# Macaron layer with routed experts: reordering the instruction streams of one attention step

## What was changed

On ScalarE, the first half of the exponentials follows the normalisation directly, and behind it come the copy of the turned input (aT) and then the copies of the previous sequence's output; the copy of the tags moves behind these, and the second half of the exponentials goes ahead of the experts' normalisation. On VectorE, the gates' arithmetic moves from ahead of the maximum and subtraction to behind them. On TensorE, the first two projections go ahead of the far token's values, and three of the four key projections go ahead of the router's transposes. On GpSimd, the two pairs of fetches and the two pairs of scatters change places.

```diff
 # GpSimd
-                if 0 <= i - 3:
-                    scatter(1, i - 3, 1 - par(i, odd), 0, LATE)
+                if 0 < i + 3 < B:
+                    gather(i + 3, 0)
                 if finish:
                     pool.wait_ge(ob_done, i)
                     nc.gpsimd.tensor_tensor(ahead[:, :], ...).then_inc(dd_done, 1)
-                if 0 <= i - 3:
-                    scatter(1, i - 3, 1 - par(i, odd), LATE, 4)
+                if 0 < i + 3 < B:
+                    gather(i + 3, 1)
                 if finish:
                     merge(i - 1, 1 - par(i, odd))
...
-                if 0 < i + 3 < B:
-                    gather(i + 3, 0)
+                if 0 <= i - 3:
+                    scatter(1, i - 3, 1 - par(i, odd), 0, LATE)
                 if project:
...
-                if 0 < i + 3 < B:
-                    gather(i + 3, 1)
+                if 0 <= i - 3:
+                    scatter(1, i - 3, 1 - par(i, odd), LATE, 4)
 # ScalarE
                 b = i + 1
-                if 0 <= i - 3:
-                    tag_rows(i - 3, 1 - par(i, odd))
...
                 if project:
                     norm_attention(b)
+                if middle:
+                    weights(i, 0)
+                if project:
+                    act.wait_ge(aT_full, b + 1)
+                    nc.scalar.copy(aT[:, WIN:WIN + S], pj[0][:, 0:S]).then_inc(aT_done, 1)
                 if finish:
                     act.wait_ge(o_full, i)
                     nc.scalar.copy(o_sb[:, :], ob[:, 0:MT_AT + NM]).then_inc(ob_done, 1)
                     act.wait_ge(p0T_full, i)
                     nc.scalar.copy(g_pT[:, :, :], ...).then_inc(p0T_done, 1)
-                if project:
-                    act.wait_ge(aT_full, b + 1)
-                    nc.scalar.copy(aT[:, WIN:WIN + S], pj[0][:, 0:S]).then_inc(aT_done, 1)
-                if middle:
-                    weights(i, 0)
+                if 0 <= i - 3:
+                    tag_rows(i - 3, 1 - par(i, odd))
...
+                if middle:
+                    weights(i, 1)
                 if route:
                     norm_experts(i - 2, par(i, odd))
-                if middle:
-                    weights(i, 1)
 # VectorE
                     norms(i, par(i, odd), project, route)
-                if 0 <= i - 3:
-                    gates(1, i - 3, 1 - par(i, odd))
...
                 if middle:
                     softmax_in(i)
+                if 0 <= i - 3:
+                    gates(1, i - 3, 1 - par(i, odd))
+                if middle:
                     if finish:
                         dve.wait_ge(o_full, i)
                     turn_weights(i, 0)
 # TensorE
+                if project:
+                    project_slots(b, (1, 2), middle, route)
                 if finish:
                     far_values(i - 1, 1 - par(i, odd))
                 if project:
-                    project_slots(b, (1, 2), middle, route)
+                    project_slots(b, range(3, 6), middle, route)
                 if route:
                     pe.wait_ge(sub_done, 2 * (i + 1) if middle else 2 * B)
                     route_t(1, i - 2, par(i, odd))
                 if project:
-                    project_slots(b, range(3, 7), middle, route)
+                    project_slots(b, range(6, 7), middle, route)
```

## The program it belongs to

```python
x = x + 0.5 * ffn(layernorm(x))
x = x + attn(layernorm(x))
x = x + 0.5 * ffn(layernorm(x))

def ffn(xt):                      # 8 experts, hidden 512, top 2
    logits = xt @ Wr + br
    gate = softmax(logits of the two largest, -inf elsewhere)
    h = relu(einsum('td,edh->teh', xt, W1) + b1)
    y = einsum('teh,ehd->ted', h, W2) + b2
    return einsum('ted,te->td', y, gate)

def attn(x):                      # 16 heads of 8
    q, k, v = x @ Wq.T, x @ Wk.T, x @ Wv.T
    # key t is seen by query s if |s - t| <= 16, or s == 0, or t == 0
    attn = softmax(where(mask, q @ k.T * 8 ** -0.5, -inf))
    return (attn @ v) @ Wo.T
```

## Where the time went without the edit

| what | before |
|---|---|
| median of 3 runs | 700.75 us (700.42 to 703.11) |
| the profiled execution's own time | 703.83 us |
| span of the profile | 702.1 us |
| busy TensorE, VectorE, GpSimd, ScalarE | 79%, 76%, 57%, 47% of the span |
| transposes of the exponentials (VectorE, line 1073), first and last start | 229.3 and 513.2 us |
| one attention step, 405.27 to 423.52 us (start of line 1568 to its next start) | 18.25 us |

### One profiled run, no edit

One profiled execution on the slowest core, in us unless ns is written; L12 is line 12 of the kernel. 1 busy time (PEld: TensorE's weight loads), 2 busy tenths in 40 slices (PEclk: granted clock), 3 DMA queues, 4 the chain that ended last, 5 costly groups with the idle time before them and its releaser, 6 DMA issues.

```text
span 702.1 us, 25589 instructions
## 1 busy us (share of the span) xinstructions
PE 555.6 (79%) x9812; PEld 461.5 (66%) x9828; DVE 535.8 (76%) x1576; ACT 331.0 (47%) x821; POOL 401.0 (57%) x667
## 2 busy tenths in 40 slices
PE   2676899999926988888888888888866989999900
PEld 2445689999924766666667766666754879888800
DVE  6899777777725788899878999878864887777734
ACT  1232344554504556666666666645633545455400
POOL 3477777840127355777777777664553667665610
PEclk9986899999967899999999999999977999999965
DMA  7621364332211000111101101110001254333166
GB/s 217 182 62 50 107 179 124 90 90 87 77 37 32 18 18 18 33 34 33 33 25 31 33 28 33 33 30 14 16 17 51 75 141 116 93 81 90 58 180 191
DMA packets 65946, 50.12 MB, mean 71 GB/s; under 512 B 7996, under 2 KB 59452, under 8 KB 65830
## 3 DMA queue, kind: packets, MB, share of 16 engines
q1 hardware_dynamic: 57190, 30.70, 16.1%
q0 software_dynamic: 8640, 17.78, 7.9%
HBM read 25.28 MB, written 23.15 MB: 69 GB/s over the span
## 4 chain that ended last, share of the span: by engine, by line
PE 49%; DVE 29%; issue 6%; POOL 5%; ACT 4%; DMA 3%; SPq 3%; POOLq 0%; DVEq 0%; ACTq 0%
PE psum L1622 7%; PE psum L1722 5%; PE psum L1762 5%; DVE w1f L1073 5%; PE psum L1724 5%; PE psum L1723 5%; PE psum L1763 5%; PE psum L1761 5%; DVE krow L1103 3%; DVE qrow L1103 2%; PE psum L1711 2%; ACT w1f L819 2%; PE psum L1592 2%; DMA xn<-result_rows 2%; PE psum L1568 1%
## 5 line engine op out<-in xcount | busy, mean ns | idle before, releaser
L1351 DVE SCALAR_TENSOR_TENSOR rl<-psum,rh 128x512 f16<-128x512 f32 x156 | 104.6, 690 | 39.4 <-ACT rh L910 39.4
L1762 PE MATMUL psum<-w2l,rh 128*128 x624 | 115.7, 219 | 0.1
L1763 PE MATMUL psum<-w2h,rl 128*128 x624 | 115.7, 219 | 0.0
L1761 PE MATMUL psum<-w2h,rh 128*128 x624 | 113.1, 219 | 0.0
L910 ACT ACTIVATE rh<-psum 128x512 f16<-128x512 f32 x156 | 93.2, 597 | 40.1 <-PE psum L1724 35.4
L717 POOL DMA_INDIRECT result_rows<-ysb,y_row x78 | 74.8, 959 | 46.1 <-DVE ysb L1370 31.5
L1722 PE MATMUL psum<-gh,w1h 128*128 128x256 f16 x312 | 86.9, 279 | 5.7 <-DVE gl L1346 3.5
L1723 PE MATMUL psum<-gl,w1h 128*128 128x256 f16 x312 | 86.4, 277 | 0.0
L1724 PE MATMUL psum<-gh,w1l 128*128 128x256 f16 x312 | 86.4, 277 | 0.0
L670 POOL DMA_INDIRECT xn<-expert_rows,y_at_i x64 | 62.5, 977 | 31.4 <-DMA expert_rows<-ysb 16.4
L659 POOL DMA_INDIRECT first_rows<-xn,slot_i x64 | 62.8, 981 | 28.7 <-issue 18.9
(11 more groups left out here) (271 smaller groups left out, 1353.8 us busy)
## 6 DMA issues: line engine op xcount, KB each, us to landing
xg<-dispatch_rows SPq DMA_DIRECT2D x39, 130.0 KB
xg<-first_rows SPq DMA_DIRECT2D x39, 128.0 KB
expert_rows<-ysb SPq DMA_DIRECT2D x39, 128.0 KB
xn<-result_rows SPq DMA_DIRECT2D x32, 128.0 KB, 2.8
xres<-in_L_attn_x_dram SPq DMA_DIRECT2D x4, 512.0 KB, 6.2
w1f<-in_L_ffn_W_dram SPq DMA_DIRECT2D x1, 2048.0 KB, 9.2
out_dram<-xres SPq DMA_DIRECT2D x4, 512.0 KB, 3.5
result_rows<-ysb,y_row POOLq DMA_INDIRECT x78
```

Source lines behind the costliest of these rows:

```text
L1351: nc.vector.scalar_tensor_tensor(out=rl[:, u, 2 * h:2 * h + 2, :].rearrange("p j s -> p (j s)"), in0=z[2 * u + h], scalar=0.0, in1=rh[:, u ...
L1761: nc.tensor.matmul(o, rh[:, u, j, a], wh, start=False, stop=False)
L1762: nc.tensor.matmul(o, rh[:, u, j, a], wl, start=False, stop=False)
L1763: last = nc.tensor.matmul(o, rl[:, u, j, a], wh, start=False, stop=(j == HC - 1))
```

## Measured

The edit hardly moved the run time (-0.47%).

| what | before | after |
|---|---|---|
| median of 19 runs each | 700.42 us | 697.17 us |
| ratio after to before, 95% interval | | 0.9953 (0.9939 to 0.9968) |
| the profiled execution's own time | 703.83 us | 696.19 us |
| span of the profile | 702.1 us | 694.5 us |
| busy TensorE, VectorE, GpSimd, ScalarE | 79%, 76%, 57%, 47% | 80%, 78%, 58%, 48% |

The kernel became 3.3 us faster, 0.47%, where 8 us were forecast. The two profiled executions lie 7.6 us apart, more than the medians.

What follows compares the result with a forecast made beforehand. VectorE was taken to set the pace in the attention stage, waiting at the first transpose for ScalarE's exponentials. Sixteen steps at about 0.5 us give 8 us, to 692.5 us, range 685 to 699.5.

Steps and rivals of the forecast that it cites:

- GpSimd's queue keeps its length and has slack, so I give the swap nothing.: GpSimd in the attention stage: exchanging fetches and scatters was given no gain or loss.
- The rival, late small exponentials and late key copies that cost 0.6 us a step: ScalarE, attention steps: output copy delays small exponentials, router's transposes hold key copies; 16 steps, 710 us; slower by over 0.5%: 0.08.
- VectorE's wait for the first exponentials is the gain: First transpose, attention stage: VectorE's waits for ScalarE, 28.0 us in 16 steps, 1.75 us each, the most to win.
- Half a microsecond a step: Attention stage: sixteen steps each gain about 0.5 us, 8 us in all.
- 0.45 were forecast: VectorE's work after the small exponentials, at 416.00 in the step shown: starts 0.45 us earlier, after a 0.3 us wait.
- Steps in which TensorE is late gain 0.7 to 1 us: Attention steps where TensorE delivers the previous output late: exponentials no longer held behind it, 0.7 to 1 us gained.

## Looking back

### Why the prediction was wrong

**The main cause.** The attention steps won about what was forecast, and the scatters of the last attention step, which GpSimd's exchange of fetches and scatters moved behind the merge of the output, took about half of it or more back. With the last step's gates, tags and scatters alone put back in their old places, the kernel took 0.9877 of the time of before (0.9838 to 0.9916); with the change as it is, 0.9953 (0.9939 to 0.9968). That is 8.6 us less against 3.3, so the last step lost 5.3 us by these ratios. By the medians it is 6.9 against 3.3 us, so 3.6 lost, and the traces show 4.2. The first loads of the second expert block wait for the scatters of the last attention step. These used to go out ahead of the merge, and the loads were hidden behind the routing of that step. Now they go out behind the merge, and the first expert matmul comes 22.15 us after the step's opening reduction (of the far token's scores, line 1145, now 1146) instead of 17.92. The gates and tags, put back with them, are not what held them: in the changed kernel's trace the tags were ready 4.5 us ahead of the first scatter.

**"GpSimd's queue keeps its length and has slack, so I give the swap nothing."** This is the step that failed. It is true inside the stage: the exchange alone left the undisturbed step (at the full clock, with no late values) unchanged at 18.2 us. It is false for the last step, where there is no fetch left to change places with, so the scatters only become later, and where another stage waits for them. The exchange alone made the kernel of before slower (1.0031, 1.0003 to 1.0059), and the time from the last step's opening reduction to the first expert matmul went to 21.15 us.

**The rival, late small exponentials and late key copies that cost 0.6 us a step: half of it occurred, and it did not set the time.** In an undisturbed step the small exponentials ended 9.43 us after the opening reduction, against 9.41 before, so they were not late. ScalarE's copies of the keys were: behind the router's turned input on ScalarE they began after 12.84 us (376.03 in a step opened at 363.19) instead of 12.24 (418.15, opened at 405.91). VectorE did not wait for them, and the step became shorter. Before:

```profile
418.15 1.35 ACT L802 CAST hi_k<-psum 128x288 f16<-128x288 f32 x4
```

After:

```profile
372.36 0.26 ACT L788 ACTIVATE ee<-dd 128x64 f32<-128x64 f32 x1
...
376.03 1.41 ACT L802 CAST hi_k<-psum 128x288 f16<-128x288 f32 x4
```

**VectorE's wait for the first exponentials is the gain: right.** At the first transpose it waited 28.0 us over the stage, and this fell to 2.3 (1.9 behind TensorE and 0.4 behind ScalarE). With the exponentials and the copy of aT alone moved back behind the output's copies, the wait stood at 25.0 us and the kernel took 708.44 us, against 702.81 before the change on the same chip. The exponentials and that copy were moved together; with the copy alone moved back the wait stayed away (0.4 us behind ScalarE), so it is the exponentials' place that removes it.

**Half a microsecond a step: right as a mean, wrong for the ordinary step.** In an undisturbed step VectorE reached its first work on the small exponentials (the shares, line 1087) 9.46 us after the reduction that opens the step (363.19 to 372.65), against 10.09 before (405.91 to 416.00). That is 0.63 us earlier, and 0.45 were forecast. The rest of the step then took 8.49 us instead of 8.15, so that 0.29 us was left of it (18.24 to 17.95). The timeline shows where that went, first one line of before, then the changed kernel:

```profile
417.03 0.27 DVE L1128 TENSOR_TENSOR g_out<-psum,headrow 16x128 f32<-16x128 f32 x1
```

```profile
369.97 1.04 ACT L819 ACTIVATE w1f<-w1f 128x1024 f32<-128x1024 f32 x1
...
370.92 0.35 ACT L773 COPY aT<-psum 128x256 f32<-128x256 f32 x1
...
371.14 1.25 DVE L1073 STREAM_TRANSPOSE w1f<-w1f 128x1024 f32<-128x1024 f32 x1
...
371.32 1.99 PE L1655 MATMUL psum<-aT,wqr 128*128 128x256 f32 x8 [0.71 <-ACT aT L773]
...
372.65 0.21 DVE L1087 TENSOR_TENSOR al<-o_sb,ee 128x32 f32<-128x32 f32 x1 [0.26 <-ACT ee L788]
...
373.25 0.61 PE L1643 MATMUL psum<-vp,g_pT 128*16 128x128 f32 x4
...
373.89 0.28 DVE L1129 TENSOR_TENSOR g_out<-psum,headrow 16x128 f32<-16x128 f32 x1
...
380.53 0.17 DVE L1224 TENSOR_TENSOR places<-psum,taken 128x16 f32<-128x16 f32 x1 [0.28 <-PE psum L1705]
```

VectorE is delayed twice, both times behind TensorE. First, TensorE's projections (line 1655) now stand ahead of the far token's values (line 1643) and idle 0.71 us for the copy of aT, which follows the exponentials on ScalarE. They start hardly later than before, 8.13 us after the opening reduction instead of 8.03, but the far token's values, which filled that gap, now come behind them. They end at 373.86, and VectorE's work on them starts 1.24 us after line 1087 instead of 1.03. Second, at line 1224 VectorE waits 0.28 us for the places' matmuls (the router's, line 1705). TensorE comes to these late: with the router's transposes moved behind most of the key projections, the last key projections wait for ScalarE's copy of the turned input, 7.2 us over the stage instead of 2.8. This wait is the same with the exponentials and the copy of aT put back, so it comes with TensorE's order; what it costs was not tried alone.

With the copy of aT delayed further, behind the output's copies, the undisturbed step grew to 18.27 us although the small exponentials came sooner, and VectorE then waited 9.7 us over the stage for the far token's values. That bears the first of the two out.

**Steps in which TensorE is late gain 0.7 to 1 us: right in the traces.** Where the values' matmuls ended late, the old order held the exponentials behind the output's copy (ScalarE waited there ten times, 17.0 us; after, once, 4.0 us, in the last step). Four such steps of before have a counterpart at the full clock after: 19.38 and 18.31 us, 18.98 and 17.98, 19.15 and 18.36, 18.48 and 17.95, a mean gain of 0.85 us. These steps made up for what the ordinary step fell short, which is luck in part, since the prediction did not count them. Over ordinary and late steps at the full clock the mean gain is 0.49 us between the two traces, and 0.29 us with the trace of the kernel whose last step is in the old order (18.32 us). Sixteen steps at about 0.5 us were forecast, 8 us; the runs of that kernel show 6.9 us by the medians and 8.6 by the ratio. How many steps are late differs from execution to execution.

**Open.** The last step's loss is 4.2 us in the traces and 3.6 to 5.3 us in the runs, whose intervals allow all of these. The exchange alone cost 2.2 us in the runs and 3.2 us in its trace. Of the 1.0 us by which that trace lost less than the changed kernel's, 0.6 is a shorter stretch of matmuls: in its last step the values' matmuls took 4.62 us, and 5.26 in the changed kernel's trace. Why the runs show less than the trace was not tried.

### What to carry to other kernels

An exchange of two pieces of work on one in-order engine is neutral only in steps that have both: look at the first and the last step, and at who waits for the moved work behind the stage. A wait that is taken off one engine is worth what the next chain leaves of it; find that chain first, here TensorE's, whose projections wait for a copy and hold up what was queued behind them. Where an instruction stands in a queue behind one that is sometimes late, moving it ahead pays most in the late steps.

### What the runs showed of the hardware

From the end of the last scatter on GpSimd to the first load that waits for it 2.36 us passed before the change (529.31 to 531.67), 2.22 after it (523.78 to 526.00), 2.36 with the last step in the old order (520.17 to 522.53) and 2.12 with the exchange alone (534.56 to 536.68). The Trainium skill, "DMA: Bandwidth & Descriptors", section "Anatomy of one DMA — SWDGE (gpsimd) path", gives a DMA issued from GpSimd a nearly constant cost of about 2 us, most of it the receipt of the write. These four gaps agree.

The same section of the Trainium skill calls the generation of descriptors small. Each scatter here, one row for each of 128 partitions, held GpSimd for 0.96 to 1.32 us; what part of that is descriptors no run here shows. After the change the hand-over waits for four of them in a row, 518.91 to 523.78, 4.87 us.
